# Per-unit entry into two attention stages, layer-norm statistics inside a loop, and a result summed and stored by block

**Trace summary.** How to read it: one execution, slowest core, us unless ns; L and a number is a source line. 1 busy time by engine, 2 the same in 40 slices (tenths; PEclk the granted TensorE clock), 3 DMA queues, 4 the chain that set the end, 5 groups by cost and what they waited for, 6 DMA issues and landing times.

```text
span 3849.9 us, 142351 instructions
## 1 busy us (share of the span) xinstructions
PE 3576.6 (93%) x52352; PEld 2869.6 (75%) x52352; DVE 3148.8 (82%) x4969; ACT 2731.4 (71%) x6586; POOL 2726.1 (71%) x3418
## 2 busy tenths in 40 slices
PE   5997999986999999999999999999999999999996
PEld 3775788864678777777777777778777777777875
DVE  6887454557999989998899988999889988899993
ACT  3664666655777777777777777777777777777773
POOL 3554233327888888887888878888788887888871
PEclk9998999997999999999999999999999999999997
DMA  2000000000111111111111111111111111111111
GB/s 96 0 0 4 1 0 0 0 22 16 43 42 44 43 40 44 42 44 44 40 44 42 44 44 40 44 41 44 44 40 44 42 44 43 41 39 36 42 34 43
DMA packets 132976, 134.76 MB, mean 35 GB/s; under 512 B 72481, under 2 KB 83234, under 8 KB 132130
## 3 DMA queue, kind: packets, MB, share of 16 engines
q1 hardware_dynamic: 132386, 126.85, 13.5%
HBM read 24.05 MB, written 2.10 MB: 7 GB/s over the span
## 4 chain that ended last, share of the span: by engine, by line
PE 66%; issue 9%; DVE 9%; POOL 6%; SPq 5%; DMA 2%; ACT 1%; DVEq 1%; POOLq 0%; ACTq 0%
PE bank L1526 7%; PE bank L1846 7%; PE bank L1806 6%; PE bank L1528 6%; PE bank L1527 6%; PE bank L1830 5%; PE bank L1857 5%; PE bank L1677 3%; SPq L480 3%; POOL rsb L641 2%; DVE tu L1321 2%; DMA V<-PTs 2%; PE bank L1691 2%; PE bank L1714 2%; PE bank L1724 2%
## 5 line engine op out<-in xcount | busy, mean ns | idle before, releaser
L641 POOL TENSOR_TENSOR rsb<-tu 128x512 f32<-128x512 f32 x768 | 994.6, 1301 | 138.4 <-DVE tu L1321 73.2
L1321 DVE TENSOR_TENSOR tu<-bank,tabs 128x1024 f32<-128x1024 f32 x768 | 918.3, 1215 | 79.9 <-ACT sq L944 38.8
L672 POOL TENSOR_TENSOR rsb<-rsb,rn 128x512 f32<-128x512 f32 x576 | 599.2, 1044 | 7.1
L981 ACT ACTIVATE P<-bank,nb,rn 128x64 f32<-128x64 f32 x1536 | 489.4, 429 | 111.3 <-POOL nb L663 55.6
L1526 PE MATMUL bank<-W_high,yTh 128*128 128x512 f32 x1152 | 524.2, 455 | 33.9 <-issue 15.5
L1806 PE MATMUL bank<-ident,rsb 128*128 128x128 f32 x3072 | 454.4, 278 | 30.7 <-POOL rsb L672 25.6
L679 POOL TENSOR_TENSOR P<-P,ri 128x1024 f32<-128x1024 f32 x192 | 368.1, 1917 | 140.1 <-DVE ri L1364 139.7
L1528 PE MATMUL bank<-W_high,yTl 128*128 128x512 f32 x1152 | 460.2, 399 | 0.0
L1527 PE MATMUL bank<-W_low,yTh 128*128 128x512 f32 x1152 | 459.9, 399 | 0.0
L1806 PEld LDWEIGHTS bank<-ident,rsb 128*128 128x128 f32 x3072 | 349.8, 141 | 110.4 <-issue 39.4
L1857 PE MATMUL bank<-W,OT 128*128 128x128 f32 x3072 | 378.4, 277 | 2.1 <-ACT OT L996 2.1
(11 more groups left out here) (162 smaller groups left out, 8314.4 us busy)
## 6 DMA issues: line engine op xcount, KB each, us to landing
QP<-PTs SPq DMA_DIRECT2D x672, 64.0 KB, 2.0
V<-PTs SPq DMA_DIRECT2D x672, 64.0 KB, 2.0
W<-attn_w_dram SPq DMA_DIRECT2D x30, 256.0 KB, 2.9
xs<-XB SPq DMA_DIRECT2D x48, 128.0 KB
xs<-XB SPq DMA_DIRECT2D x48, 127.0 KB
W<-attn_w_dram SPq DMA_DIRECT2D x5, 512.0 KB, 4.1
XA<-x_dram SPq DMA_DIRECT2D x4, 512.0 KB, 6.0
W<-cross_w_dram SPq DMA_DIRECT2D x1, 2048.0 KB, 10.3
```

The lines of the kernel that those rows point to most:

```text
L641: pool.tensor_tensor(r, t[:, 0], t[:, 1, :, ::-1, :], ALU.add).then_inc(C.rsum.sem, 1)
L672: pool.tensor_tensor(r, r, rn[:, k:k + 8].unsqueeze(2).to_broadcast([T, 8, DH]), ALU.mult).then_inc(C.normed.sem, 1)
L981: e = act.activation(pv[:, h], SPS[r][:, c * 2 * WIN:(c + 1) * 2 * WIN].rearrange("t (b k) -> t b k", b=2), ACT.Exp, bias=nb[:, r * 8 + c: ...
L1321: dve.tensor_tensor(t, ps, tb, ALU.mult).then_inc(C.rotated.sem, 1)
```

**Timings so far.**

| what | before |
|---|---|
| time, median of 3 runs | 3843.95 us (3843.27 to 3847.53) |
| the profiled execution's own time, and its span | 3851.72 us, 3849.9 us |
| busy: PE, DVE, ACT, POOL | 93%, 82%, 71%, 71% |
| PE busy from 500 to 600 us (cross attention) | 100.00 of 100.00 us |
| DVE busy from 500 to 600 us | 50.88 of 100.00 us |
| PE busy from 860 to 900 us (layers begin) | 9.19 of 40.00 us |
| PE busy from 3820 to 3850 us (end) | 12.68 of 30.00 us |
| PE idle before its first work of cross attention, of the layers | 21.57 us, 33.73 us |

**Task.**

```python
def reference(x, ctx_1024, ...):           # both (32, 128, 128)
    x = x + self_attn(_layernorm(x), ...)               # causal, 16 heads of 8
    x = x + cross_attn(_layernorm(x), ctx_1024, ...)    # 16 heads of 64
    x = x + decoder(_layernorm(x), ...)                 # six layers
    return x

def decoder(x, ...):
    for i in range(6):
        x = attn_layer(shift_tokens(x), ...) + x        # 16 heads of 64, window 32
        x = ffn_layer(shift_tokens(x), ...) + x
    return x
```

**Patch.** POOL may stage unit u for cross attention and for the first layer as soon as `ln_step` says that this unit is normalised; the engines' waits at the head of these two stages are lowered by one pass. The statistics of the third norm are taken in the cross loop, one unit per turn, four units behind the newest. POOL's two clears of the probability tiles move to the end of self-attention, and its first `W_low` subtraction is issued in six pieces. At the end, `XA + XB` is added and stored in four parts: the first five blocks, then one block at a time.

```diff
             # SyncE, end
-            sp.wait_ge(pass_done, PASSES_BEFORE_LAYERS + 1)
-            sp.dma_start(out.rearrange("b t d -> t b d"), XA[:, :].rearrange("t (b d) -> t b d", d=D)).then_inc(out_sem, 16)
-            sp.wait_ge(out_sem, 16)
+            for i, (a, b) in enumerate(((0, 5 * FB), (5 * FB, 6 * FB), (6 * FB, 7 * FB), (7 * FB, UNITS))):
+                sp.wait_ge(summed, i + 1)
+                sp.dma_start(out[a:b].rearrange("b t d -> t b d"), XA[:, a * D:b * D].rearrange("t (b d) -> t b d", d=D))\
+                  .then_inc(out_sem, 16)
+            sp.wait_ge(out_sem, 4 * 16)
             # GpSimd, stage of cross_attention
+                    pool.wait_ge(ln_step, u + (3 * UNITS + 1))
                     pool.wait_ge(C.xT_ps.sem, C.xT_ps.before(n, 1))
             # GpSimd, stage of layers
                     pool.wait_ge(C.xT_ps.sem, C.xT_ps.before(n, 1))
+                    if w.kind == "entry":
+                        pool.wait_ge(ln_step, u + (5 * UNITS + 1))
             # GpSimd, the order of the stages
             norm_pass(1)
             self_attention(1)
-            norm_pass(2)
-            cross_attention(3)
-            norm_pass(3)
-
-            pool.wait_ge(pass_done, PASSES_BEFORE_LAYERS)
+            pool.wait_ge(pass_done, 2)
             pool.memset(PTF[0], 0.0)
             pool.memset(PTF[1], 0.0).then_inc(probs_zero, 1)
+            norm_pass(2)
+            cross_attention(2)
+            norm_pass(3)
+
             pool.wait_ge(attnw_high, QKV_CHUNKS)
-            pool.tensor_tensor(W_low[:, :], W[:, 0:QKV], W_high[:, :].bitcast(FP32), ALU.subtract)\
-                .then_inc(attnw_split, QKV_CHUNKS)
+            for c in range(QKV_CHUNKS):
+                a = slice(c * BANK, (c + 1) * BANK)
+                pool.tensor_tensor(W_low[:, a], W[:, a], W_high[:, a].bitcast(FP32), ALU.subtract).then_inc(attnw_split, 1)
             # ScalarE and TensorE alike
-            cross_attention(3)
+            cross_attention(2)
...
-            act.wait_ge(pass_done, PASSES_BEFORE_LAYERS)
+            act.wait_ge(pass_done, PASSES_BEFORE_LAYERS - 1)
             # VectorE, norm_pass: no statistics of its own for k == 3
-                else:
+                elif k == 2:
                     with dve.Fori(0, UNITS // NU) as o:
                         unit_stats(o)
             # VectorE, cross_attention
+                def statistics(w):
+                    n, u = w.n, w.u
+                    dve.wait_ge(C.updated.sem, C.updated.of(n, 1))
+                    dve.bn_stats(cols(stats, u * 6, 6), cols(XA, u * D, D)).then_inc(ln_step, 1)
+
                 def turn_cross(t):
                     t.run(store_o, 3, 0)
+                    t.run(statistics, 4)
                     t.run(store_pT, 2, 0)
             # VectorE, layers
+                def add_input(w):
+
+                    if w.kind != "drain":
+                        return
+                    m, a = w.n, (w.u if w.u > 4 else 0) * (FB * D)
+                    b = (w.u + 1) * (FB * D)
+                    dve.wait_ge(CF.upd.sem, CF.upd.of(m, 1))
+                    dve.tensor_tensor(XA[:, a:b], XA[:, a:b], XB[:, a:b], ALU.add).then_inc(summed, 1)
...
                     t.unit(rowmax, 1, 0)
+                    t.block(add_input, -4)
...
-            dve.wait_ge(CF.upd.sem, CF.upd.of(LAYERS * NFB - 1, 1))
-            dve.tensor_tensor(XA[:, :], XA[:, :], XB[:, :], ALU.add).then_inc(pass_done, 1)
```

More of the change, by code:

```diff
@@ L192, in build @@
         out_sem = sem("out_sem")
+        summed = sem("summed")
         const_made = sem("const_made")
@@ L1981, in _ @@
             pe.wait_ge(attnw_in, 16)
-            cross_attention(3)
+            cross_attention(2)
             pe.wait_ge(down_in, 16 * LAYERS)
-            pe.wait_ge(pass_done, PASSES_BEFORE_LAYERS)
+            pe.wait_ge(pass_done, PASSES_BEFORE_LAYERS - 1)
             layers()
```

**Predicted.** TensorE bounds the loops, but the change acts where it stands idle. Savings of 4.6 (cross entry), 12.6 (layer entry) and 9.4 (end) sum to 26.6 us, from 3843.95 to about 3817 us; range 3807 to 3829 us.

**Effect.** Run time went down by 0.62%.

The changed kernel takes 3818.47 us (median of 5 runs, 3812.32 to 3824.61) against 3843.27 us of the kernel before in the same series (5 runs, 3839.47 to 3847.53). The ratio is 0.9938 with a 95% interval of 0.9922 to 0.9954, that is 17.7 to 30.0 us less. The prediction was 3817 us, in a range of 3807 to 3829.

What follows compares the result with a forecast made beforehand.

Steps and rivals of the forecast that it cites:

- Cross entry: Before cross attention: POOL still makes all four reciprocal deviations before it stages, so it begins about 4.6 us earlier, not ten.
- Layer entry: Before the layers: the weights end last, so the first stage copy comes at about 874.0 instead of 886.66, 12.6 us.
- Pieces: First low-half subtraction before the layers: six pieces bring nothing, as the stage copy stands behind all; some 0.4 us for issues.
- The step that failed: Before the layers: normalisation ends earlier than the first stage copy, forecast at about 874.0.
- End: After the last block: addition about 0.7 us, 256 KB store 3.4 us; saves 3.7 and 5.7, or 9.4 us.
- Cross loop: In the cross loop: the 32 statistics meet a DVE half idle, so they cost little.
- strongest way to a slower time: Layers start in another phase, each four-unit group settles 0.7 us later, 48 times, 34 us: about 3851 us; slower given 0.04.

**Why the prediction was right, and the step of it that failed.**

The main cause of the 24.8 us is that TensorE stands idle for less time between the stages and at the end: 4.7 us less ahead of cross attention, 12.3 us less ahead of the layers and 10.1 us less behind the last block, 27.2 us in all by one profile of each kernel; the prediction had 4.6, 12.6 and 9.4, or 26.6. Each term came out within 0.7 us, so the sum did not come right by errors that cancel. The measured ratio allows 17.7 to 30.0 us. An entry is counted here from the last update of the stage before to POOL's first stage copy, its copy of the first unit, with which the next stage begins. With the new end alone the kernel was 3.9 to 13.9 us faster, with the new entries alone 4.6 to 19.6 us; each had its own stretches shortened and the others as they were before.

*Cross entry.* The forecast said that POOL, which makes all four groups of reciprocal deviations before it stages anything, sets the begin, so that 4.6 us are saved and not ten. The first stage copy came 4.7 us earlier, right behind the last deviation, and with the wait for the whole pass put back exactly these 4.7 us were lost.

*Layer entry.* The forecast was a chain of weights: load issued when cross attention ends, ACT's rounding, POOL's subtraction, stage copy. The trace shows POOL idle for 2.44 us until the rounding ended. Normalisation is a second chain beside it, and what any part of the change brings is limited by which chain ends later. Put back one at a time, the statistics taken in the norm pass cost 5.3 us of their 7.4, the wait for the whole pass 2.1 us, POOL's two clears behind the norm 1.0 of their 3.6 us. In that place the parts do not add up; together they moved the begin from behind the normalisation and the clears to behind the weights.

*Pieces.* The forecast allowed 0.4 us for issuing the subtraction in six pieces and said that they bring nothing. They cost 0.7 us: 7.39 us against 6.65 in one piece, and with one piece the first stage copy came 1.0 us sooner behind the last cross update (0.3 of that from the load).

*The step that failed.* "Normalisation ends earlier than that", said the forecast, meaning ahead of the first layer stage copy. It did not, since the forecast let POOL's subtractions and DVE's normalisation run side by side at no cost. DVE's last group of eight normalisations took 9.56 us beside POOL's two weight subtractions, against 2.27 us with the wait for the whole pass put back, where the subtractions come after. It ended at 865.67 us on the trace's axis, 0.15 us behind the stage copy. In the changed kernel it cost no time, as DVE was next needed at 867.34 and the first units had long been normalised. In three kernels with a part put back it did delay the first layer product behind the stage copy, by 0.2 us with the subtraction in one piece or the clears put back and by 0.5 us with the statistics put back.

*End.* One block's addition took 0.69 us as forecast, and the last 256 KB store 2.7 us from issue to the end instead of the 3.4 assumed, hence 10.1 us and not 9.4. No cost of the earlier additions and stores can be seen: with the new end alone the drain of the layers, from the last stage copy to the last update, took 116.4 us against 116.2.

*Cross loop.* The 32 statistics cost nothing that can be seen: 426.2 us from the first stage copy to the last with them in the loop and without. Three other kernels with them took 428.6 to 428.8 us, but the difference lies ahead of the first statistic, and from the third copy to the last all took 405.5 us.

The forecast's strongest way to a slower time, layers that start in another phase and lose 0.7 us with every group of four units, did not come about. The profiled pair shows the layers 8.1 us shorter, but with the same entries and the old end they took 2948.4 us against 2949.0 before, so the entries alone do not bring this. Over eight profiles, with and without the new entries, the layers took 2940.8 to 2949.3 us; what sets this stays open, and an effect of the change of two or three us cannot be told from it.

**What to carry to other kernels.**

Where a stage begins behind two chains, work out when each ends before you shorten one: here 7.4 us of statistics were worth 5.3, and 3.6 us of clears 1.0, because the weights ended last after them. Look also at what stands in an engine's own order ahead of the first operation of the next stage: here the copy stood behind all six pieces of the subtraction, so signalling them one by one brought nothing and cost 0.7 us. Whether pieces pay where the consumer stands between them was not tried. When two profiles differ by more than the medians, compare stretches between the same instructions, and see with a partial undo which stretches follow the change.

**What the runs showed of the hardware that was not expected.**

A DVE normalisation (128x128, SBUF to SBUF) that takes 0.35 us alone was held here for as long as wide POOL instructions ran beside it. The view of that source line in the kernel with the subtraction in one piece (duration ns: least, median, greatest):

```profile
L1177 DVE TENSOR_SCALAR XB<-XA,mv,rstd x32: 334/346/6818, 855.2 to 872.7; - x32
```

and in the kernel with whole passes waited for, where no wide POOL instruction runs beside it:

```profile
L1176 DVE TENSOR_SCALAR XB<-XA,mv,rstd x32: 346/346/348, 856.2 to 865.9; - x32
```

One of them took 6.82 us beside a POOL subtraction of 6.65 us. With the two clears back behind the norm the longest took 3.75 us and ended just behind both clears, which ran back to back from 860.84 to 864.39 us. In the changed kernel those beside the six pieces of 1.28 us took 1.30 to 1.43 us, and the one beside the second subtraction of 1.82 us took 1.84 us. POOL lost little: its six pieces took 7.39 us beside DVE and 7.36 us without, and 7.59 us at most, with the statistics put back.

The Trainium skill, SBUF — State Buffer, section "Who interferes with whom", states of a DVE operation in a two-port mode and a GpSimd operation, which share one pair of ports: "Whoever issues first gets the shared pair for the whole instruction", while the other fully blocks. The 6.82 us beside 6.65 us agree with that, if this operation runs in such a mode, which no trace here shows. One measurement here differs: beside POOL's deviations, 128x8 instructions of 1.67 us, DVE's eight normalisations still took 2.27 to 2.28 us together, so a POOL instruction that is long but moves little did not hold DVE for its length; there the measurement decides.
